# Which queue writes the zeros of a scratch tensor, and when: one attention and mixture-of-experts block

## The edit

SyncE writes xs in seven parts, one in each pass of its attention loop, behind the weights of the next group and of one expert. A part is 19 rows per partition (15 in the last). The loop on SyncE is unrolled, so that each part has constant bounds. ScalarE no longer issues the fill, and the scatter waits for seven DMAs in place of three.

```diff
             sp.wait_ge(hl_set, B)
-            with sp.Fori(1, KV) as g:
+            xe = xs.rearrange("(p r) w -> p r w", p=P)
+            share = DUMMY // P // (KV - 1) + 1
+            for g in range(1, KV):
                 sp.wait_ge(attwo_split, g)
                 sp.dma_start(att_raw[:, :], attw[g]).then_inc(attw_in, 16)
                 load_expert(g - 1)
+                lo, hi = (g - 1) * share, min(g * share, DUMMY // P + 1)
+                sp.dma_start(xe[:, lo:hi, :], empty[:, None, :].to_broadcast([P, hi - lo, ROW])).then_inc(xs_empty, 16)
...
-            act.wait_ge(empty_set, 2)
-            xe = xs.rearrange("(p r) w -> p r w", p=P)
-            for c in range(3):
-                rows = slice(c * (E * B * 2 + 1) // 3, (c + 1) * (E * B * 2 + 1) // 3)
-                n_rows = rows.stop - rows.start
-                act.dma_start(xe[:, rows, :], empty[:, None, :].to_broadcast([P, n_rows, ROW])).then_inc(xs_empty, 16)
...
-                    pool.wait_ge(xs_empty, 48)
+                    pool.wait_ge(xs_empty, 16 * (KV - 1))
```

## What the kernel has to compute

```python
# x: (4, 256, 256); cond: (4, 128); NHEADS, KVHEADS, HEAD_DIM, TOP_K = 32, 8, 64, 4
q_emb = relu(cond @ W3 + b3)
h0 = relu(((n * x + sum(x, axis=1)) * q_emb[:, None, :]) @ W2 + b2)

h = rms(h0, ln_w)
q, k = rope(h @ wq, h @ wk); v = h @ wv
scores = where(causal, q @ k.T / sqrt(HEAD_DIM), -1e30)
x1 = h0 + (softmax(scores) @ v) @ wo

h = rms(x1, ff_ln_w)
topv, topi = top_k(h @ wg, TOP_K)
weights = zeros.at[..., topi].set(softmax(topv))
y = (silu(h @ w1[e]) * (h @ w3[e])) @ w2[e]        # every expert e
out = x + x1 + sum_e(weights[e] * y[e])
```

## Baseline

| What | Value |
|---|---|
| time, median of 3 runs | 642.87 us |
| profiled execution, its own time / its span | 644.71 us / 642.7 us |
| busy: TensorE, GpSimd, VectorE, ScalarE | 501.3, 338.4, 303.4, 281.3 us |
| longest parts of the chain of waits: TensorE, VectorE, issue, DMA, GpSimd, ScalarE's queue | 71%, 6%, 6%, 5%, 5%, 4% |
| fill of xs (three issues) | 5869.5 KB each, median 58.2 us from issue to landing |
| a group's weights, att_raw (eight issues) | 640.0 KB each, median 3.9 us from issue to landing |
| an expert's weights (sixteen issues) | 768.0 KB each, median 8.9 us from issue to landing |

### Profiler output for the unedited kernel

How to read it: one execution, slowest core, us unless ns; L and a number is a source line. 1 busy time by engine, 2 the same in 40 slices (tenths; PEclk the granted TensorE clock), 3 DMA queues, 4 the chain that set the end, 5 groups by cost and what they waited for, 6 DMA issues and landing times.

```text
span 642.7 us, 11835 instructions
## 1 busy us (share of the span) xinstructions
PE 501.3 (78%) x3243; PEld 368.0 (57%) x3244; DVE 303.4 (47%) x906; ACT 281.3 (44%) x930; POOL 338.4 (53%) x446
## 2 busy tenths in 40 slices
PE   2800088999999999999999997661039999999970
PEld 2700066777777877777778775550015666666640
DVE  6610054656555556566565555583004444444441
ACT  4500066666666666666656666210013333333320
POOL 6110037777677767777676654017723554554550
PEclk9665589999999999999999999565559999999995
DMA  8799999410201002020040000003323555555546
GB/s 289 315 213 227 206 236 252 110 63 2 90 0 67 23 0 90 0 90 0 0 188 0 2 1 34 17 30 110 113 88 60 93 85 91 94 85 91 91 53 205
DMA packets 41722, 61.07 MB, mean 95 GB/s; under 512 B 3026, under 2 KB 37460, under 8 KB 41684
## 3 DMA queue, kind: packets, MB, share of 16 engines
q1 hardware_dynamic: 16836, 32.13, 14.8%
q10 hardware_dynamic: 16560, 18.03, 13.7%
q0 software_dynamic: 8304, 10.64, 10.3%
HBM read 29.76 MB, written 32.07 MB: 96 GB/s over the span
## 4 chain that ended last, share of the span: by engine, by line
PE 71%; DVE 6%; issue 6%; DMA 5%; POOL 5%; ACTq 4%; ACT 1%; SPq 1%; POOLq 0%; DVEq 0%
PE psum L645 13%; PE psum L477 8%; PE psum L503 7%; PE psum L389 7%; PE psum L489 7%; PE psum L662 6%; PE psum L391 6%; PE psum L390 6%; ACTq L752 4%; POOL xs L1286 4%; PE psum L451 3%; PE psum L470 3%; DMA att_raw<-in_attw 2%; PE psum L635 2%; PE psum L653 2%
## 5 line engine op out<-in xcount | busy, mean ns | idle before, releaser
L1253 POOL TENSOR_TENSOR prob<-prob,rinv 128x256 f32<-128x256 f32 (+1 forms) x128 | 103.1, 826 | 64.4 <-DVE rinv L980 64.4
L761 ACT ACTIVATE prob<-psum,nmax 128x128 f32<-128x128 f32 (+1 forms) x256 | 103.9, 422 | 45.2 <-DVE nmax L973 45.2
L1300 POOL DMA_INDIRECT acc<-o_sb,token x47 | 73.4, 1562 | 82.9 <-DVE o_sb L1161 63.8
L1242 POOL TENSOR_TENSOR rot<-rc,rs_ 128x160 f32<-128x160 f32 x128 | 64.0, 523 | 93.9 <-DVE rs_ L962 93.0
L645 PE MATMUL psum<-exp_w,xtT 128*128 x188 | 90.9, 606 | 0.4 <-issue 0.4
L973 DVE TENSOR_REDUCE nmax<-psum 128x2 f32<-128x256 f32 (+1 forms) x128 | 65.4, 553 | 25.7 <-PE psum L477 25.3
L477 PE MATMUL psum<-kT,qT 64*128 64x128 f32 (+1 forms) x512 | 59.7, 352 | 0.0
L451 PE MATMUL psum<-sm,rot 128*128 128x128 f32 x128 | 21.5, 291 | 48.7 <-ACT v_sb L781 46.8
L769 ACT ACTIVATE pT<-psum 128x768 f32<-128x768 f32 x64 | 51.8, 809 | 12.8 <-PE psum L489 12.8
L503 PE MATMUL psum<-pT,v_sb 128*64 128x256 f32 (+1 forms) x512 | 57.0, 344 | 0.0
L489 PE MATMUL psum<-sm,prob 128*128 128x128 f32 x384 | 54.9, 279 | 0.8 <-POOL prob L1253 0.7
(11 more groups left out here) (155 smaller groups left out, 1066.6 us busy)
## 6 DMA issues: line engine op xcount, KB each, us to landing
xs<-empty ACTq DMA_DIRECT2D x3, 5869.5 KB, 58.2
exp_w<-in_expw SPq DMA_DIRECT2D x16, 768.0 KB, 8.9
xt<-xs SPq DMA_DIRECT2D x47, 136.5 KB, 2.3
att_raw<-in_attw SPq DMA_DIRECT2D x8, 640.0 KB, 3.9
total<-acc SPq DMA_DIRECT2D x8, 256.0 KB, 4.8
xTs<-in_xT SPq DMA_DIRECT2D x4, 256.0 KB, 4.5
acc<-y SPq DMA_DIRECT2D x4, 256.0 KB, 2.2
res<-total SPq DMA_DIRECT2D x4, 256.0 KB, 3.3
```

The costliest lines, as they stand in the source:

```text
L761: ins = act.activation(prob[:, p, h, c], psum[:, S_BANK + h, c], ACT.Exp, bias=nmax[:, p, t, h:h + 1], accum_out=rsum[:, p, t, h:h + 1])
L1242: pool.tensor_tensor(r[:, t, 0:GH + 1, a, :], c[:, t, :, a, :], s[:, t, :, 1 - a, :], ALU.add)
L1253: ins = pool.tensor_tensor(pr, pr, rinv[:, p, t, :, None].to_broadcast([P, 2, w]), ALU.mult)
L1300: pool.indirect_dma_start(out=acc[n % 2], out_offset=bass.IndirectOffsetOnAxis(token[:, s:s + 1], 0), in_=o_sb[:, s, :], in_offset=None, c ...
```

## Timing with the edit

The kernel now needs 6.9% less time.

The changed kernel took 601.49 us (median of 10 runs, 596.75 to 602.77), the kernel before 644.85 us (10 runs, the three known ahead among them). The ratio is 0.931, 95% interval 0.928 to 0.934. The profiled execution of the changed kernel took 600.04 us, with a span of 598.0 us.

A forecast was written before the change was run, and what follows sets the result against it. The prediction took ScalarE's instruction stream, held by issuing the zeros, to bound the kernel where the change acts. It summed 642.9 - 44.6 - 2 - 1 = about 595 us, range 590 to 602.

The forecast's parts named there:

- ScalarE's stand: Issuing the zeros before the transposes, ScalarE stands until 51.34 us, then 27.83 us more, to 79.2 us, on the chain of waits.
- The strongest way to the other side: In seven groups each part holds SyncE 12 us, next weights come late: 86 us given back, about 681 us; slower 0.01.
- Traffic in the loop: In the attention loop, other DMA traffic does not slow TensorE: 8.3 matmuls per us with engines full, 8.0 nearly idle.
- estimate of 11 us for a part: In the loop, each of seven parts takes some 11 us at 240 GB/s, gone before the next weights are asked for.
- The start of the transposes: Keys' and queries' transposes on TensorE start at about 35.0 us, when rot is ready, instead of 79.64 us: 44.6 us saved.
- The weights' wait and the warmer clock: Next group's weights no longer wait behind the zeros, 2 us; TensorE may stay warm from just before 34 us, 1 us.
- Given back at the end of the attention and behind it: End of the attention and later stages: the prediction's sum has no term for a loss there.
- The base: Time of the whole kernel before the change, from which the prediction subtracted its savings: 642.9 us.

## Afterwards

### Why the prediction was right, and where its sizes were off

**The main cause.** Before, ScalarE issued 18 MB of zeros in three DMAs and could not go on to its next instruction until the third was taken by its queue: the first issue took 0.45 us, the second 17.94 and the third 27.83 us, until 79.2 us, and ScalarE idled for 45.30 us. From the timeline of the kernel before:

```profile
32.89 0.45 ACTq L752 DMA_DIRECT2D xs<-empty  x1
...
33.38 17.94 ACTq L752 DMA_DIRECT2D xs<-empty  x1
```

In that time TensorE did nothing, as the window from 34.0 to 79.2 us shows (its busy time comes first, then its weight loads, VectorE, ScalarE, GpSimd):

```profile
34.00:79.20 45.20, 0.00 (x0) 0.00 (x0) 1.88 (x9) 0.00 (x0) 0.96 (x3) 0.53 1.13 226
```

The change let ScalarE's copy run at 34.68 us and TensorE's transposes at 35.89 us in place of 79.64: 43.75 us of the 44.7 us by which the two profiled spans differ. The prediction said that ScalarE's stand was on the path, and that without it the transposes would wait for rot, the rotated queries and keys that GpSimd makes. Both came out so.

**It is a queue that still holds zeros that costs.** With the first third of the zeros put back on ScalarE, at the old place, the issue took 0.44 us and the kernel 603.4 us. With all of them issued by ScalarE in seven parts, one in each of the first seven head groups, no issue took over 0.45 us and the kernel took 600.9 us. With all seven parts issued at once by SyncE, the later six held SyncE for 7 to 14 us each, until the next head group's weights were asked for some 32 us late, and the kernel took 647.7 us (one run). So an issue was cheap where its queue was empty, on ScalarE, or held 1,408 KB of weights asked for just before, on SyncE in the changed kernel (0.43 us for a part). Behind earlier zeros it took longer on either engine, from 5 us, for the second copy of the smallest part when every part was written twice on SyncE, to 27.83 us for the third issue on ScalarE, which is about the time of its 6 MB at 226 GB/s. It is the engine's own queue that counts: in the kernel before, SyncE's issue of weights at 84.96 us took 0.35 us while ScalarE's zeros still filled the DMA engines (240 GB/s from 85 to 97 us). How many rows or bytes a queue takes in before it holds its engine is not shown. The Trainium skill, "DMA: Bandwidth & Descriptors", section "Issuing engines are not separate DMA queues", says that starting DMAs on several engines saves only the sequencer's issue time, which is usually small beside the DMA itself. The runs agree on the first point, since the choice of engine made no difference once the parts were spread (600.9 and 601.5 us); on the second the measurement decides: the second and the third issue took 17.94 and 27.83 us, beside a median of 58.2 us from issue to landing.

**The strongest way to the other side** was that each part would hold SyncE for 12 us, for 681 us. That figure took the 27.83 us of the third issue as a price per row, which the cheap third above disproves; each part took 0.43 us. With every part written twice, the second copy held SyncE for 5 to 8 us in each group, and the kernel still took 599.0 us, as SyncE had nothing else to do until the next group's weights were due.

**Traffic in the loop.** The prediction said that it does not slow TensorE. Five head groups took 197.41 us without the zeros, 197.40 us with them and 197.46 us with every part written twice. Its estimate of 11 us for a part was low: a part landed 17.9 us after its issue, behind 1,408 KB of weights on the same queue; the head group lasts 39.5 us, so it was gone in time. The fill was complete at about 296 us, some 90 us ahead of the first scatter and not 25, which changed nothing.

**The sizes.** The prediction summed to a gain of 48 us and a time of 595 us; the medians differ by 43.4 us, and the time was 601.5 us, only 0.5 us inside the upper end of its range (590 to 602). The path was right; the terms add up to too much. Four of them, the first three from the two profiled executions, whose spans differ by 44.7 us:
- The start of the transposes: 44.6 us forecast, 43.75 us measured. rot was ready at 35.84 us in place of 34.96, as the prologue, whose code is the same, ran 0.9 us later in this execution.
- The weights' wait and the warmer clock: 3 us forecast, 2.2 us measured: SyncE asked for the third head group's weights 45.94 us sooner, where the transposes had started 43.75 us sooner. GpSimd's wait of 1.66 us went; with a third of the zeros back on ScalarE it was 2.58 us, and the third group's weights were asked for 2.6 us later than in the changed kernel. The clock did not simply stay warm: from 44 to 48 us, behind a stretch in which TensorE was busy for 2.26 of 4 us, it was granted at 0.57 of 2.4 GHz, mostly the lower level of 1.2 GHz, and four transposes that had taken 0.66 us at 35.89 us took 1.12 us at 44.25 us.
- Given back at the end of the attention and behind it, forecast as nothing: the 45.95 us by which the last head group's weights were asked for sooner had become 45.30 us at the end of the last value product and 44.07 us at the first scatter (430.65 and 386.58 us). The 1.2 us between these two went in the routing, which ran at a granted clock of 0.57 in place of 0.64; 0.7 us came back in the tiles. That the change causes this is not shown.
- The base: three runs gave 642.9 us for the kernel before, ten gave 644.85 us. From the higher base the same sum would have been 597 us.

What stays open is why the kernel before took 654.6 us on the chip of the experiments, while the three kernels there that spread all or most of the fill took 599 to 603 us. A slower fill would hold ScalarE longer, and there the zeros went at 207 to 216 GB/s in the run with all parts at once, against 226 in the kernel before; but no trace of the kernel before was taken on that chip.

### What to carry to other kernels

Large DMAs issued one behind the other from an engine that also computes can be a hidden wait: look for a long issue row of that engine's queue on the chain of waits, and for a gap of the same length in the engine's own row. Cut such a transfer into parts that are each issued when the earlier parts have landed, and place them behind the loads that must not wait; the choice of the issuing engine then mattered by less than the runs' own spread. Moving it whole to SyncE's queue only moved the wait to the next weights on that queue (647.7 us, in one run).

### What was not expected of the hardware

The price of an issue was not a matter of its rows: 5,504 rows of 1,092 bytes were taken in 0.44 us by an empty queue, 2,432 of them took 0.43 us behind 1,408 KB of weights, and 12 to 14 us in a queue that held several earlier parts. And DMA engines that were full for 47.5 us at 216 GB/s left TensorE busy for 43.83 us of that stretch.
